# Feed-forward: transposes of the output behind the fourth down product, their sum behind the tenth chunk, and the high part of the input made by GpSimd

### What is the reference?

```python
def _L0_ffn_ref(x, router_w, W1, b1, W2, b2):
    ...
    expert_weights = jnp.where(expert_weights > 1e-06, expert_weights, 0.0)
    h = jax.nn.gelu(jnp.einsum('bsd,edf->ebsf', x, W1) + b1[:, None, None, :], approximate=False)
    out_e = jnp.einsum('ebsf,efd->ebsd', h, W2) + b2[:, None, None, :]
    return jnp.einsum('be,ebsd->bsd', expert_weights, out_e)

h = h + _L0_ffn_ref(_layernorm(h, axis=-1), ...)
```

### What was edited?

Four places. TensorE transposes the previous group's output behind the down product of chunk 3 instead of chunk 6. VectorE adds the transposed output behind its work on chunk 9 instead of chunk 8. The high part of the next group's input is made by GpSimd behind the low part of chunk 6, instead of by ScalarE behind chunk 9. The semaphore between the two parts of the input split gives way to a drain on GpSimd. For the first group GpSimd waits until all the transposed inputs are there, and then makes both parts.

```diff
@@ GpSimd
+            def x_high(g, xpar):
+                wait(pool, up_done, 16 * g - 16)
+                pool.tensor_copy(x_hi[:, xpar].rearrange("p (b d) -> p b d", b=4), group_rows(H2, g))
+
             def x_low(g, xpar):
                 hi, lo = (x[:, xpar].rearrange("p (b d) -> p b d", b=4) for x in (x_hi, x_lo))
-                wait(pool, x_hi_ready, g + 1)
-                wait(pool, up_done, 16 * g - 16)
+                pool.drain()
                 pool.tensor_tensor(lo, group_rows(H2, g), hi.bitcast(F32), ALU.subtract).then_inc(x_split, 1)
 
+            pool.wait_ge(xt_evac, groups)
+            x_high(0, 0)
             x_low(0, 0)
...
+                    if c == 6 and ongroup(g + 1):
+                        x_high(g + 1, (par + 1) % 2)
                     if c == 10 and ongroup(g + 1):
                         x_low(g + 1, (par + 1) % 2)
@@ VectorE
-                    if c == 8 and ongroup(g - 1):
+                    if c == 9 and ongroup(g - 1):
                         wait(dve, ott_done, g)
                         rows = group_rows(H, g - 1)
                         dve.tensor_tensor(rows, rows, E[:].rearrange("p (b d) -> p b d", b=4), ALU.add)
@@ ScalarE
-            def x_high(g, xpar):
-                wait(act, up_done, 16 * g - 16, own=True)
-                act.activation(x_hi[:, xpar].rearrange("p (b d) -> p b d", b=4), group_rows(H2, g),
-                               ACT.Copy).then_inc(x_hi_ready, 1)
-
-            x_high(0, 0)
-
...
-                    if c == 9 and ongroup(g + 1):
-                        x_high(g + 1, (par + 1) % 2)
@@ TensorE
-                    if c == 6 and ongroup(g - 1):
+                    if c == 3 and ongroup(g - 1):
                         wait(pe, ffn_added, g - 1)
                         wait(pe, ot_ready, g)
                         for k in range(4):
```

More of the change, by code:

```diff
@@ L263, in build @@
         weighed, lo_even, lo_odd = sem("weighed"), sem("lo_even"), sem("lo_odd")
-        x_hi_ready = sem("x_hi_ready")
         f_zeroed = sem("f_zeroed")
```

### What did one profiled run look like?

The page is one execution under the profiler, slowest core; times in us unless marked ns, Lnnn a source line. Parts: engine busy times, 40 slices in busy tenths (PEclk is TensorE's granted clock), DMA queues, the critical chain, the costliest instruction groups (busy, mean ns, idle before and its releaser), DMA issues.

```text
span 2023.4 us, 43675 instructions
## 1 busy us (share of the span) xinstructions
PE 1721.6 (85%) x10679; PEld 1432.8 (71%) x10680; DVE 1342.2 (66%) x3793; ACT 1194.1 (59%) x3446; POOL 1015.5 (50%) x1773
## 2 busy tenths in 40 slices
PE   3999999999999759888988877799999996307887
PEld 2999999999999646666666656477777875206776
DVE  6777777777778666666666666588877785303443
ACT  0666666666666437666666663188888885004554
POOL 2455555555555324334444340277777773475555
PEclk7999999999999859999999998699999997558999
DMA  3000000000000280000000000000000003013330
GB/s 132 1 0 0 0 0 0 0 0 0 0 0 1 74 84 1 1 0 0 0 0 0 0 6 0 0 7 11 10 10 10 10 14 95 28 33 47 48 46 17
DMA packets 53554, 34.85 MB, mean 17 GB/s; under 512 B 10403, under 2 KB 49471, under 8 KB 53367
## 3 DMA queue, kind: packets, MB, share of 16 engines
q1 hardware_dynamic: 41226, 27.99, 6.2%
q0 software_dynamic: 12272, 6.22, 2.3%
HBM read 19.00 MB, written 17.86 MB: 18 GB/s over the span
## 4 chain that ended last, share of the span: by engine, by line
PE 51%; DVE 15%; issue 11%; DVEq 9%; POOLq 4%; ACT 4%; POOL 4%; DMA 1%; ACTq 1%; SPq 1%
PE bank L293 20%; PE bank L1535 6%; PE bank L1559 6%; PE bank L1522 6%; DVE parts L1115 3%; PE bank L1567 3%; ACT bank L1362 3%; POOL sorted_x L672 2%; DVEq L1216 2%; DVEq L1278 1%; DVE small L1215 1%; DVE small L1017 1%; PE bank L1527 1%; DVE arena L1099 1%; POOLq L323 1%
## 5 line engine op out<-in xcount | busy, mean ns | idle before, releaser
L293 PE MATMUL bank<-parts 128*128 128x512 f32 x2304 | 605.7, 409 | 49.7 <-DVE parts L1115 37.9
L293 PEld LDWEIGHTS bank<-parts 128*128 128x128 f32 x2304 | 424.2, 193 | 179.4 <-DVE parts L1115 96.1
L609 POOL TENSOR_TENSOR parts<-arena,parts 128x512 fp32r<-128x512 f32 x128 | 164.5, 1285 | 279.9 <-ACT parts L1355 279.9
L1362 ACT ACTIVATE bank<-bank,vecT 128x512 f32<-128x512 f32 x256 | 169.3, 661 | 119.4 <-PE bank L293 118.3
L1316 ACT ACTIVATE arena<-bank,small 128x128 f32<-128x128 f32 x512 | 180.2, 378 | 81.4 <-DVE small L1034 81.4
L1323 ACT ACTIVATE arena<-bank 128x512 f32<-128x512 f32 x128 | 76.5, 598 | 150.9 <-PE bank L293 146.1
L1422 ACT ACTIVATE arena<-bank,small 128x128 f32<-128x128 f32 x512 | 146.3, 368 | 26.7 <-issue 17.8
L684 POOL DMA_INDIRECT out<-arena x71 | 110.3, 1554 | 82.5 <-DVE arena L1294 78.7
L1126 DVE TENSOR_TENSOR bank<-bank,arena 128x512 f32<-128x512 f32 x128 | 89.6, 700 | 92.3 <-ACT bank L1362 88.2
L1535 PE MATMUL bank<-arena 128*128 128x128 f32 x1024 | 132.0, 283 | 0.9 <-ACT arena L1309 0.9
L1488 ACT ACTIVATE arena<-bank,arena 128x128 f32<-128x128 f32 x284 | 81.2, 369 | 85.4 <-PE bank L1779 85.4
(11 more groups left out here) (341 smaller groups left out, 3882.3 us busy)
## 6 DMA issues: line engine op xcount, KB each, us to landing
sorted_x<-empty SPq DMA_DIRECT2D x1, 4579.5 KB, 39.5
arena<-sorted_x SPq DMA_DIRECT2D x71, 64.5 KB, 1.8
out<-big SPq DMA_DIRECT2D x16, 256.0 KB, 2.3
big<-in_L_ffn_w SPq DMA_DIRECT2D x1, 2048.0 KB, 9.3
con<-in_constants SPq DMA_DIRECT2D x1, 1731.5 KB, 8.8
out<-arena POOLq DMA_INDIRECT x71
sorted_x<-wide,arena POOLq DMA_INDIRECT x64, 2.3
arena<-in_L_ffn_W SPq DMA_DIRECT2D x1, 1023.0 KB
```

The source lines that it names most:

```text
L293: last = eng.matmul(dst, lhs[a], rhs[b], start=start and k == 0, stop=stop and k == 2)
L609: pool.tensor_tensor(hid_lo[:, c % 4], hid[:, (c // 2) % 2], hid_hi[:, c % 4].bitcast(F32), ALU.subtract).then_inc(lo_even, 1)
L1362: act.activation(ring[c % 4][:], ring[c % 4][:], ACT.Gelu, bias=fb1[:, c:c + 1]).then_inc(gelu_done, 1)
```

### What were the times without the change?

| | before |
|---|---|
| median of 3 runs | 2024.43 us (2018.21 to 2030.45) |
| profiled execution, own time / span | 2025.21 us / 2023.4 us |
| busy, share of the span: TensorE (PE), VectorE (DVE), ScalarE (ACT), GpSimd (POOL) | 85%, 66%, 59%, 50% |
| feed-forward groups | about 750 to 1203 us of the span |
| in 850 to 950 us: PE, DVE, ACT, POOL busy of 100 us | 89.5, 64.3, 69.7, 42.1 us |
| granted TensorE clock in the stretches of one group | 1.00 in some, 0.94 in others |

### What happened to the run time?

New time over old: 0.9753, so faster.

| | before | changed |
|---|---|---|
| median | 2024.07 us (4 runs, 2018.21 to 2030.45) | 1974.97 us (4 runs, 1973.29 to 1976.2) |
| ratio to before | | 0.9753, 95% interval 0.9735 to 0.977 |
| span of the profiled execution | 2023.4 us | 1974.4 us |
| feed-forward stage, first product to last transposes | 747.43 to 1201.60: 454.2 us | 746.01 to 1152.91: 406.9 us |
| period of an inner group | 28.0 or about 29.2 us | 25.4 us |

The kernel is 49.1 us faster. The stage that was edited is 47.3 us shorter, so nearly all of the gain lies there. In the changed file the product's line is L292 instead of L293, the low part L1121 instead of L1115, the sum L1148 instead of L1142, the transposes L1627 instead of L1630.

The account below looks back on a forecast made before the run. Bound: VectorE's odd-chunk low parts, 3.16 us per chunk pair, plus one TensorE hole per group. Groups of 25.9 instead of 28.4 us save 37 us over fifteen; about a quarter off leaves 28 us: 1996 us, range 1986 to 2010.

Parts of the forecast that it names:

- The hole and its cause: Feed-forward stage: TensorE stands still 2.48 us per group because VectorE waits 2.83 us for transposes behind down product 6.
- GpSimd hides the copy: Input split: GpSimd, half idle, takes ScalarE's one copy per group between two Gelus and should hide it.
- What the sum and the transposes still cost: Per feed-forward group: 0.4 us for VectorE's sum and following work, 0.2 us for TensorE's transposes; a group takes 25.9 us.
- taking off a quarter of the sum: Feed-forward saving: the 37 us over fifteen groups is cut by about a quarter, leaving 28 us.
- The prediction's own sum: Feed-forward stage: groups of 25.9 us instead of a mean of about 28.4 save 2.5 us fifteen times, 37 us.
- new small waits: Feed-forward groups: small waits newly arising after the change, one of two reasons for deducting about a quarter of 37 us.
- groups that stay long: Feed-forward groups remaining long after the change, the other reason for deducting about a quarter; some took 29.2 us before.

### Why was the prediction right in its mechanism and too small in its size?

The main cause of the measured gain: before, VectorE stood at the sum of the previous group's output and waited 2.83 us for transposes that TensorE issues only behind its seventh down product. Behind that wait, in VectorE's program, stood the weighing and the low part that TensorE needed next, so TensorE stood still for about 2.5 us in each of 15 groups (2.47 to 2.50 us in twelve of them, 2.19 in three). The change moves the transposes forward and the sum back; the wait disappears (43.0 us in all before, 0.8 us after), and a group takes 25.4 us instead of 28.0 or about 29.2 us. The stage fell from 454.2 to 406.9 us, the kernel from 2024.07 to 1974.97 us (ratio 0.9753, 0.9735 to 0.977).

**The hole and its cause: right.** Moving the transposes alone gave 1977.74 us (ratio 0.9775, 0.9752 to 0.9798); moving the sum alone gave 1983.99 us (0.9813, 0.9795 to 0.9832), with the wait cut to 0.55 us. Each removes most of the hole, so the gains of the two are alternatives and not terms of a sum.

**GpSimd hides the copy: right.** The prediction let GpSimd make the high part of the next input, a copy, at no cost. Moving this copy alone gave a ratio of 1.0011 (0.9998 to 1.0023). It takes 0.61 us on GpSimd, which had time: in the changed kernel, in the group looked at, GpSimd still waits 1.38 us for its next chunk behind the copy. That ScalarE lost it was worth nothing in the kernel before, because there a wait of 2.08 us for VectorE followed the copy and its Gelu; without the copy the wait is 2.29 us.

**What the sum and the transposes still cost: right in kind, too large.** The prediction put 0.4 us per group on the sum with its statistics and 0.2 us on the transposes, and so expected groups of 25.9 us. Measured is 25.38 us for a group against eight chunk pairs of 3.15 us, 25.2 us: 0.2 us for all of it. In a pair without extra work VectorE waits about 1.0 to 1.1 us for ScalarE ahead of the odd weighing, and the work put in went into that wait.

**The step that failed: taking off a quarter of the sum.** The prediction's own sum was 37 us, fifteen times the step from a mean of 28.4 us per group to 25.9. It then took off 9 us for new small waits and for "groups that stay long", and forecast 28 us, with the range down to 1986 us. The small waits that came are the 0.2 us per group named above, less than the 25.9 us already held, and no group stayed long. Seven of the groups before took 1.0 to 1.3 us more than the same groups of a variant that kept its clock, because TensorE's granted clock had fallen: behind one hole of 2.5 us it averaged 0.75 of 2.4 GHz for 6.7 us, in part at 0.50 (1.2 GHz). The holes were the reason, as that variant shows, the kernel before with each hole filled by 16 transposes that nobody reads: VectorE's wait was still 42.8 us in total, but the granted clock read 1.00, every inner group took 28.0 us, and the stage was 8.0 us shorter (the kernel 2012.51 us, ratio 0.9956, 0.9945 to 0.9968). The cost of the long groups was thus a second cost of the same hole. The mean of 28.4 us held it, rightly, and the deduction took it back out.

With nothing taken off, the forecast would have been a gain of 37 us; with groups of 25.4 instead of 25.9 us as well, 45 us. The stage gave 47.3.

The sum as measured: filling the holes, which kept the clock up, took the stage from 454.2 to 446.1 us, 8 us; the change, which removes the holes themselves, took it to 406.9 us, 39 us more, which is about fifteen times 28.0 - 25.4 = 2.6 us. The remaining 2 us of the 49 lie outside the stage. The only code that changed there is the first split of the input, and it is the router that releases the first product in both kernels. The profiled executions of the six kernels begin the stage anywhere from 744.56 to 747.43 us, with no order that follows their times, so 2 us are within the spread.

The Trainium skill bears on this: "TensorE: Matmul & The Clock Gate", in Part 1 on the clock gate, says that a hardware monitor sets TensorE's clock by how busy it has recently been, with the low state at half of 2.4 GHz. The trace agrees, with 0.50 behind an idle stretch and 1.00 where the stretch was filled. The same section of the Trainium skill also says that the monitor does not start afresh with the kernel, so the moment of the change varies; that fits that only some of the equal holes cost clock time (0.75 behind the hole that ended at 962 us, 1.00 behind the one that ended at 991 us), but no run here tests it.

What stays open is a small rest: 0.2 us per group between moving the transposes alone (25.57 us) and the whole change (25.38 us). The traces point to the sum's place and not to the copy: with the transposes moved alone, the low part behind the sum came 3.50 us after the one before it instead of 3.25, and its weighing began, right behind the sum, at 964.10 us, before ScalarE began the copy at 964.12. No run separates the two, and their times overlap.

### What carries over to other kernels?

A wait in the middle of an engine's program is paid by everything behind it in that program: find it in the timeline as the idle time ahead of one instruction, and move either its producer forward or the waiting instruction behind the work that others need; one of the two may do. When a periodic hole on TensorE goes, add what the slow matmuls behind it cost, read as the difference between long and short periods in the same trace, to the hole itself; a mean over long and short periods holds that cost already, so do not take it off again. Extra work put into an engine's regular slack is nearly free, so price only what exceeds the slack (here 0.2 us was measured where 0.6 had been estimated).

### What did the runs show of the hardware?

- Of fifteen idle stretches of 2.2 to 2.5 us on TensorE, one in each group of about 28 us, seven came with a stretch at a granted clock of 0.50 (1.2 GHz), at a cost of 1.0 to 1.3 us each; behind the other eight it stayed at 1.00 (2.4 GHz). Sixteen transposes that nobody reads, 1.91 us per group, prevented it and saved 8.0 us of the stage.
- GpSimd copies 128x512 to the rounded 32-bit type in 0.61 us, as fast as ScalarE (0.62 us), while its subtraction of the same shape takes 1.29 us.
